# In the fourth layer, POOL copies a tile's row numbers and weights one tile later

## The chip, the cores and the metric

The kernel runs on one core of a Trainium2 chip. The metric is the device time of one execution in microseconds; lower is better.

## The reference, cut to what matters

A stream `x` of 4 x 512 tokens with 512 channels passes four layers. Each adds the output of a feed-forward part to it; the input of that part is mixed first by a scan over the sequence. The layers are a mixture of 17 experts with packed 4-bit weights, one of 64 experts, a dense float8 one, and again one of 64 experts. The change lies in the last, whose core is:

```python
probs = jax.nn.softmax(x @ router_w.T, axis=-1)
wts, idx = jax.lax.top_k(probs, 8)          # 8 of 64 experts for each token
pos = jnp.arange(R) - starts[e_s]           # place within the expert
valid = pos < 64                            # an expert takes 64 rows at most
xg = zeros((64, 64, 512)).at[e_s, pos_c].add(where(valid, x[tok_s], 0))
h = silu(xg @ w1.T) * (xg @ v1.T)           # 64 x 192 for each expert
y = h @ w2.T                                # 64 x 512 for each expert
out = zeros((T, D)).at[tok_s].add(y[e_s, pos_c] * weight)
```

So there are 64 tiles of 64 rows, one for each expert, and each tile's 64 result rows are multiplied by their weights and added to the output rows of their tokens. Several experts add to the same token.

## The kernel before

The kernel is a row of stages with barriers between them. The last one is `tiles_stage` with the name `tiles3`; it begins after a stage (`chain_stage`) that wrote the 64 tiles' rows to `l3_x_rows` in DRAM, each row with its token's number and its weights behind its 512 values, and wrote the residual stream to `out_rows`, the kernel's output.

`tiles_stage` goes through the tiles n = 0 to 63 with a ring of RING = 4 buffers for everything. The program writes out the first 8 steps and the last ones; between them runs a loop whose body holds 4 steps. In step n each engine does this, always in this order:

- SP (queue of loads): the gate and up weights `wgu` of tile n (L1357), its rows `xg` (L1360), the down weights `wd` of tile n-2 (L1371). The load of `xg` of tile n waits until the row numbers and weights of tile n-4 have been copied out of the same buffer (semaphore `facts_kept`, L1359). SP takes its loads strictly in this order, so what stands behind `xg` waits too.
- PE: turns `xg` of tile n+1 (`turn_x`, L1432), 8 matmuls for gate and up of tile n (L1444), turns the middle of tile n-2 (L1453), 4 matmuls for the down projection of tile n-3 (L1462).
- ACT and DVE: copies, silu, the product `mid` (L1539) and, on DVE, `y` of tile n-3 times its weights `share` (`keep_y`, L1547). `keep_y` needs `share` of its own tile.
- POOL: `facts(n)` and `add(n-3)`. `facts` copies a tile's row numbers `ids` (L1391) and weights `share` (L1392) out of `xg`; it waits for the tile's load, for the add of the tile that used the buffers four tiles earlier (`summed`) and for that tile's `y`. `add` issues an indirect DMA (L1398) that adds the 64 rows `y` to `out_rows` at the rows in `ids`. Two adds may touch the same token, so each waits until the one before has landed:

```python
after(pool, summed, 16 * d.n)
s.apart(pool, y_kept, d.n + 1)
pool.indirect_dma_start(sums, ..., y[d.j][:, :], None, compute_op=ALU.add).then_inc(summed, 16)
```

`back(k)` is the tile k before. `apart` is a wait of its own instruction (L56) with a semaphore increment behind it (L57); `after` is a plain wait (L66).

Of the kernel before, what the change touches and what calls it, by code (L numbers as in the profile page):

```python
# [62 lines left out]
def after(eng, sem, value):  # L63

    if not isinstance(value, int) or value > 0:
        eng.wait_ge(sem, value)  # L66
# [1201 lines left out]
def ring_steps(eng, body, tiles, lag, beside=False):  # L1268

    def side_turn(turn):
        for h in range(2):
            for j in range(RING):
                body(Tile(2 * turn + h, j), turn, h)

    done = 2
    if beside:  # L1280
        side_turn(0)
        with eng.Fori(1, TILES // 2 - 1) as turn:
            side_turn(turn)
        side_turn(TILES // 2 - 1)
        done = TILES
    else:
        for n in range(done * RING):
            body(Tile(n // RING, n % RING), None, None)
    rounds = (tiles - 1) // RING
    with eng.Fori(done, rounds) as q:  # L1290
        for j in range(RING):
            body(Tile(q, j), None, None)
    for n in range(rounds * RING, tiles + lag):
        body(Tile(n // RING, n % RING), None, None)


def tiles_stage(nc, name, r, dtype, inner, ident, x_rows, y_rows, gu_dram, d_dram, planned=None,
# [9 lines left out]
    T, n_t = r.tile, r.tiles  # L1307
# [4 lines left out]
    with Stage(nc, name) as s:  # L1312
# [30 lines left out]
        @block.sync  # L1343
        def _(sp):
            if side:
                side.begin_sync(sp)

            def step(t, turn, h):
                if t.exists(n_t):
                    if planned:  # L1350
                        e, at, fresh = planned.load_of(sp, t.n)
                        after(sp, gu_done, t.n - RING + 1)
                        sp.dma_start(whole(wgu, at), gu_dram[bass.ds(e, 1), :, :].rearrange("e p n -> (e p) n"), cond=fresh)\
                          .then_inc(gu_in[t.j], 16)
                    else:
                        after(sp, gu_done, t.n - RING + 1)
                        sp.dma_start(whole(wgu, t.j), gu_dram[bass.ds(t.n, 1), :, :].rearrange("e p n -> (e p) n")).then_inc(gu_in[t.j], 16)  # L1357
                    if sums is not None:
                        after(sp, facts_kept, 2 * (t.n - RING + 1))  # L1359
                    sp.dma_start(xg[t.j][:, :], x_rows[bass.ds(t.n * T, T), :]).then_inc(xg_in[t.j], 16)  # L1360

                d = t.back(2)
                if d.exists(n_t):
                    if planned:
                        e, at, fresh = planned.load_of(sp, d.n)
                        after(sp, y_done, d.n - RING + 1)
                        sp.dma_start(whole(wd, at), d_dram[bass.ds(e, 1), :, :].rearrange("e p n -> (e p) n"), cond=fresh)\
                          .then_inc(down_in[d.j], 16)
                    else:
                        after(sp, y_done, d.n - RING + 1)  # L1370
                        sp.dma_start(whole(wd, d.j), d_dram[bass.ds(d.n, 1), :, :].rearrange("e p n -> (e p) n")).then_inc(down_in[d.j], 16)  # L1371
                if turn is not None:
                    side.sync(sp, turn, h, t.j)
            ring_steps(sp, step, n_t, 2, beside=side is not None)

        @block.gpsimd
        def _(pool):
            def products(t):

                pool.wait_ge(chain, 2 * t.n + 2)  # L1380
                pool.tensor_tensor(sil[t.j][:, :], den[t.j][:, :], gu[t.j][:, 0:inner], ALU.mult).then_inc(gated, 1)  # L1381
                pool.wait_ge(gated, t.n + 1)
                after(pool, m_turned, t.n - RING + 1)
                pool.tensor_tensor(mid[t.j][:, :], sil[t.j][:, :], gu[t.j][:, inner:], ALU.mult).then_inc(mid_done, 1)

            def facts(t):

                after(pool, summed, 16 * (t.n - RING + 1))
                after(pool, y_kept, t.n - RING + 1)
                s.apart(pool, xg_in[t.j], 16 * (t.q + 1))  # L1390
                pool.tensor_copy(ids[t.j][:, :], xg[t.j][:, DIM:DIM + 1].bitcast(INT32)).then_inc(facts_kept, 1)  # L1391
                pool.tensor_copy(share[t.j][:, :], xg[t.j][:, bass.ds(DIM + 1 + t.n, 1)]).then_inc(facts_kept, 1)  # L1392

            def add(d):

                after(pool, summed, 16 * d.n)
                s.apart(pool, y_kept, d.n + 1)
                pool.indirect_dma_start(sums, bass.IndirectOffsetOnAxis(ap=ids[d.j][:, :], axis=0), y[d.j][:, :], None,  # L1398
                                        compute_op=ALU.add).then_inc(summed, 16)

            def step(t, turn, h):
                if low and t.exists(n_t):
                    products(t)
                d = t.back(3)
                if sums is not None:
                    if t.exists(n_t):
                        facts(t)
                    if d.exists(n_t):
                        add(d)
                elif d.exists(n_t):  # L1410
                    pool.wait_ge(y_kept, d.n + 1)
                    pool.dma_start(y_rows[bass.ds(d.n * T, T), :], y[d.j][:, :]).then_inc(y_out[d.j], 16)  # L1412
                if turn is not None:
                    side.gpsimd(pool, turn, h, t.j)

            if side:
                side.begin_gpsimd(pool)
            ring_steps(pool, step, n_t, 3, beside=side is not None)
            if sums is not None:
                pool.wait_ge(summed, 16 * n_t)  # L1420
                return
            for j in range(RING):
                pool.wait_ge(y_out[j], 16 * ((n_t + RING - 1 - j) // RING))
# [582 lines left out]
```

## Time and profile before

| | us |
|---|---|
| runs of the kernel, median (lowest to highest) | 4028.63 (4017.82 to 4031.26) |
| the profiled execution, its time | 4027.86 |
| its span in the profile | 4026.1 |
| first and last add of the fourth layer, start | 3537.09 and 4015.98 |

The span is from the first instruction to the last, the time is that of the whole execution, 1.8 us more. All times below are microseconds from the span's start. The fourth layer's tiles stage fills the last 13% of it. There the mean TensorE clock granted was 0.85 of full between 3570 and 3980.

### The profile page before, as it was taken

Reading aid. Unit: us, or ns where it says so; the run is one execution under the profiler, and the core shown is the slowest. Engines: PE = TensorE matmul, PEld = TensorE weight load, DVE = VectorE, ACT = ScalarE, POOL = GpSimd, SP = SyncE. Lnnn points to the kernel's source line nnn. Section 1 sums busy time; section 2 is a strip of 40 time slices with the busy share of each in tenths; the row PEclk is TensorE's granted clock in tenths of the full one; section 3 lists DMA queues with packets and bytes.
Section 4 is the critical chain, followed back from the end, with each engine's and each line's share of the span. In section 5 each row is a group of like instructions: output and inputs, shape, how many; then the busy total and the mean of one; then the engine's idle time right before and its main releaser. Section 6 shows DMA issues by size and latency. Waiting matters only on the chain. (4 is left out here: it accounts for less than half of the span.)

```text
span 4026.1 us, 45043 instructions
## 1 busy us (share of the span) xinstructions
PE 2099.5 (52%) x8359; PEld 1104.5 (27%) x8360; DVE 2276.1 (57%) x3312; ACT 1065.4 (26%) x1937; POOL 1718.1 (43%) x1938
## 2 busy tenths in 40 slices
PE   0000012288788789992321157777344445387776
PEld 0000002144444445551111033333222223232222
DVE  6568873177777774114576467887577777311111
ACT  0010000143433432110101056666344444211110
POOL 0005542544444442005327546665667776322222
PEclk9999995599888989996655589999766666688888
DMA  8786766523232333215743255545642221276654
GB/s 213 172 181 136 152 171 266 195 84 115 91 120 94 120 107 133 70 57 143 252 174 119 84 184 180 166 153 164 164 124 76 69 55 29 62 211 180 183 175 125
DMA packets 229969, 558.46 MB, mean 139 GB/s; under 512 B 75261, under 2 KB 100478, under 8 KB 222596
## 3 DMA queue, kind: packets, MB, share of 16 engines
q1 hardware_dynamic: 144868, 317.70, 25.1%
q0 software_dynamic: 60976, 187.20, 15.9%
q10 hardware_dynamic: 24048, 52.70, 5.5%
q8 instruction: 28, 0.46, 0.0%
q14 instruction: 49, 0.40, 0.0%
HBM read 636.95 MB, written 289.52 MB: 230 GB/s over the span
## 5 line engine op out<-in xcount | busy, mean ns | idle before, releaser
L1444 PE MATMUL tiles_ps_g<-tiles_wgu,tiles_xgT 128*128 (+1 forms) x2056 | 722.3, 494 | 5.0 <-DVE tiles_mid L1539 2.2
L1462 PE MATMUL tiles_ps_y<-tiles_wd,tiles_midT 128*128 (+2 forms) x1222 | 509.7, 534 | 5.5
L1444 PEld LDWEIGHTS tiles_ps_g<-tiles_wgu,tiles_xgT 128*128 128x128 f32 (+2 forms) x2056 | 322.7, 164 | 254.9 <-issue 167.2
L1795 POOL TENSOR_TENSOR all_hT<-all_hT 128x512 f32<-128x512 f32 x192 | 245.6, 1300 | 304.9 <-DVE all_hT L1753 301.1
L1486 ACT ACTIVATE tiles_xgT<-tiles_ps_x 128x512 bf16<-128x512 bf16 (+2 forms) x353 | 196.7, 557 | 555.3 <-PE tiles_ps_x L1432 544.7
L1412 POOL DMA_DIRECT2D l_y_rows<-tiles_y x289 | 168.5, 583 | 366.9 <-DVE tiles_y L1550 347.2
L732 POOL DMA_INDIRECT l_x_rows<-send_rows,send_picked x208 | 212.8, 1023 | 140.5 <-DVE send_picked L700 77.4
L1444 PE MATMUL tiles_ps_u<-tiles_wgu,tiles_xgT 128*128 x776 | 266.4, 486 | 0.0
L1536 DVE RECIPROCAL tiles_den<-tiles_den 128x192 bf16<-128x192 bf16 x192 | 259.8, 1353 | 6.6
L1432 PE MATMUL tiles_ps_x<-all_ident,tiles_xg 128*128 128x128 f32 (+1 forms) x644 | 101.1, 287 | 307.6 <-DMA tiles_xg<-l_x_rows 167.1
L1539 DVE TENSOR_TENSOR tiles_mid<-tiles_sil,tiles_ps_g 64x192 f32<-64x192 f32 x64 | 22.2, 346 | 356.3 <-ACT tiles_sil L1498 341.1
L1462 PEld LDWEIGHTS tiles_ps_y<-tiles_wd,tiles_midT 128*128 128x128 f32 (+2 forms) x1222 | 170.0, 150 | 172.5 <-issue 148.6
L503 PE MATMUL route_ps_lgT<-all_hT,route_gw 128*16 (+3 forms) x64 | 37.1, 734 | 317.7 <-DMA route_gw<-in_l_router 317.7
L1432 PEld LDWEIGHTS tiles_ps_x<-all_ident,tiles_xg 128*128 128x128 f32 (+1 forms) x644 | 75.0, 157 | 419.2 <-issue 418.8
L1381 POOL TENSOR_TENSOR tiles_sil<-tiles_den,tiles_gu 128x192 bf16<-128x192 bf16 x192 | 104.0, 542 | 193.1 <-DVE tiles_den L1536 190.1
L921 POOL DMA_INDIRECT l_x_rows<-chain_rows,chain_picks x128 | 149.1, 1165 | 78.1 <-DVE chain_run L1216 40.3
L1444 PEld LDWEIGHTS tiles_ps_u<-tiles_wgu,tiles_xgT 128*128 128x128 f32 x776 | 149.1, 192 | 105.9 <-issue 5.7
L1737 DVE RECIPROCAL all_hT<-all_hT 128x512 f32<-128x512 f32 x48 | 160.9, 3353 | 7.4 <-DVE all_hT L1735 5.9
L1498 ACT ACTIVATE tiles_sil<-tiles_ps_g 128x384 f32<-128x384 f32 (+1 forms) x161 | 68.3, 424 | 363.4 <-PE tiles_ps_g L1444 202.6
L1432 PE MATMUL tiles_ps_x<-all_ident_bf,tiles_xg 128*128 128x128 bf16 x768 | 76.2, 223 | 161.3 <-DMA tiles_xg<-l_x_rows 95.9
L1391 POOL COPY tiles_ids<-tiles_xg 64x1 int32<-64x1 int32 x64 | 11.3, 177 | 349.1 <-DMA out_rows<-tiles_y,tiles_ids 319.6
L1539 DVE TENSOR_TENSOR tiles_mid<-tiles_sil,tiles_ps_u 128x384 f32<-128x384 f32 x97 | 53.1, 548 | 187.8 <-ACT tiles_sil L1498 187.8
(304 smaller groups left out, 4513.9 us busy)
## 6 DMA issues: line engine op xcount, KB each, us to landing
tiles_wgu<-l_gate_up SPq DMA_DIRECT2D x97, 1536.0 KB
tiles_wd<-l_down SPq DMA_DIRECT2D x97, 768.0 KB
tiles_wgu<-l_gate_up_bf SPq DMA_DIRECT2D x192, 384.0 KB
l_x_rows<-route_zeros SPq DMA_DIRECT2D x24, 2048.0 KB, 29.1
tiles_wgu<-in_l_gate_up SPq DMA_DIRECT2D x64, 768.0 KB
tiles_wd<-l_down_bf SPq DMA_DIRECT2D x192, 192.0 KB
l_gate_up<-unpack_gate_up_out ACTq DMA_DIRECT2D x68, 384.0 KB
tiles_xg<-l_x_rows SPq DMA_DIRECT2D x97, 256.0 KB, 3.1
```

The lines of the kernel that those rows point to most:

```text
L732: pool.indirect_dma_start(x_rows, off, rows[j][:, :], None).then_inc(sent[j], 16)
L921: pool.indirect_dma_start(x_rows, bass.IndirectOffsetOnAxis(ap=picks[i % 3][:, k:k + 1], axis=0), rows[i % 3][:, :], None, bounds_check=r_ ...
L1381: pool.tensor_tensor(sil[t.j][:, :], den[t.j][:, :], gu[t.j][:, 0:inner], ALU.mult).then_inc(gated, 1)
L1412: pool.dma_start(y_rows[bass.ds(d.n * T, T), :], y[d.j][:, :]).then_inc(y_out[d.j], 16)
L1432: last = pe.transpose(ps_x[:, kt, :], xg[t.j][:, kt * P:(kt + 1) * P], ident[0:T, 0:T])
L1444: last = pe.matmul(ps[b][:, 0:hi - lo], xgT[t.j][:, kt, :], home(wgu, at, kt)[:, lo:hi], start=kt == 0, stop=kt == CT - 1)
L1462: last = pe.matmul(ps_y[t.j % 2][:, :], midT[t.j][:, c, :], home(wd, at, c), start=c == 0, stop=c == IC - 1)
L1486: act.activation(xgT[t.j][:, :, :], ps_x[:, :, :], ACT.Copy).then_inc(x_kept, 1)
L1536: dve.reciprocal(den[t.j][:, :], den[t.j][:, :]).then_inc(chain, 1)
L1539: dve.tensor_tensor(mid[t.j][:, :], sil[t.j][:, :], ps_u[b][:, u_at:u_at + inner], ALU.mult).then_inc(mid_done, 1)
L1737: dve.reciprocal(self.df, self.df).then_inc(self.finish, 1)
L1795: add = lambda a, b: pool.tensor_tensor(a, a, b, ALU.add).then_inc(self.sums, 1)
```

## The change

In `step` of POOL, the copies `facts` are made for tile n-1 in step n, no longer for tile n. The order within the step stays: first the copies, then the add of tile n-3. `exists` is false for the tile -1 in the first step and true for tile 63 in step 64.

```diff
@@ -1403,8 +1403,9 @@
                     products(t)
                 d = t.back(3)
                 if sums is not None:
-                    if t.exists(n_t):
-                        facts(t)
+                    f = t.back(1)
+                    if f.exists(n_t):
+                        facts(f)
                     if d.exists(n_t):
                         add(d)
                 elif d.exists(n_t):
```

The diff moves rows on POOL alone; only the line numbers behind L1403 shift by one. In what follows the semaphores carry the names of the stages that used their numbers first: here `unpack_gate_up_loaded1` is `summed`, `tiles0_gated` is `y_kept`, and the four `route0_...` are the loads of `xg` into the four buffers. POOL's rows at the start of the stage before the change, up to the third add:

```order
L1391 COPY tiles_ids<-tiles_xg 64x1 [waits route0_experts_out]
L1392 COPY tiles_share<-tiles_xg 64x1
L1391 COPY tiles_ids<-tiles_xg 64x1 [waits route0_experts_in]
L1392 COPY tiles_share<-tiles_xg 64x1
L1398 DMA out_rows<-tiles_y,tiles_ids 2112x512 [waits tiles0_gated]
L1391 COPY tiles_ids<-tiles_xg 64x1 [waits route0_ids,unpack_gate_up_loaded1,tiles0_gated]
L1392 COPY tiles_share<-tiles_xg 64x1
L1398 DMA out_rows<-tiles_y,tiles_ids 2112x512 [waits unpack_gate_up_loaded1,tiles0_gated]
```

The same place with the change:

```order
L1391 COPY tiles_ids<-tiles_xg 64x1 [waits route0_experts_out]
L1392 COPY tiles_share<-tiles_xg 64x1
L1398 DMA out_rows<-tiles_y,tiles_ids 2112x512 [waits tiles0_gated]
L1391 COPY tiles_ids<-tiles_xg 64x1 [waits route0_experts_in]
L1392 COPY tiles_share<-tiles_xg 64x1
L1398 DMA out_rows<-tiles_y,tiles_ids 2112x512 [waits unpack_gate_up_loaded1,tiles0_gated]
```

The copies of tile 3 (`route0_experts_in`) stood ahead of the first add and now stand behind it; those of each later tile likewise move behind one add more, and with that the wait on `summed` in them asks for an add that is one older.

POOL's rows at the end of the stage before the change:

```order
L1391 COPY tiles_ids<-tiles_xg 64x1 [waits route0_experts_in,unpack_gate_up_loaded1,tiles0_gated]
L1392 COPY tiles_share<-tiles_xg 64x1
L1398 DMA out_rows<-tiles_y,tiles_ids 2112x512 [waits unpack_gate_up_loaded1,tiles0_gated] x4
L35 UNCONDITIONAL_BRANCH [waits unpack_gate_up_loaded1]
```

And with the change:

```order
L1391 COPY tiles_ids<-tiles_xg 64x1 [waits route0_experts_in,unpack_gate_up_loaded1,tiles0_gated]
L1392 COPY tiles_share<-tiles_xg 64x1
L1398 DMA out_rows<-tiles_y,tiles_ids 2112x512 [waits unpack_gate_up_loaded1,tiles0_gated] x3
L35 UNCONDITIONAL_BRANCH [waits unpack_gate_up_loaded1]
```

The copies of tile 63 now stand behind the add of tile 60, and three adds follow them, no longer four.

## Rows read from the trace of the kernel before

**Rows 1.** The page, the chain that ended last, by line
```profile
DMA out_rows<-tiles_y,tiles_ids 9%; DMA tiles_xg<-l_x_rows 1%; PE tiles_ps_g L1444 0%; PE tiles_ps_y L1462 0%; POOL tiles_ids L1391 0%; POOL tiles_share L1392 0%; POOLq L57 0%; DVE tiles_y L1547 0%; PE tiles_ps_x L1432 0%; POOLq L1392 0%; POOLq L66 0%; POOL out_rows L1398 0%; POOLq L56 0%; SPq L1357 0%; POOLq L1290 0%
```

**Rows 2.** Waits from 3490 to the end: total us, times, longest
```profile
POOL tiles_ids L1391 <- DMA out_rows<-tiles_y,tiles_ids: 319.6, 60, 6.6
...
PE tiles_ps_x L1432 <- DMA tiles_xg<-l_x_rows: 130.2, 51, 31.0
```

**Rows 3.** POOL in order of time: the adds of tiles 4, 57 and 63
```profile
3562.07 1.43 POOL L1398 DMA_INDIRECT out_rows<-tiles_y,tiles_ids  x1 [0.54 <-issue]
...
3988.51 1.42 POOL L1398 DMA_INDIRECT out_rows<-tiles_y,tiles_ids  x1 [0.54 <-issue]
...
4015.98 1.40 POOL L1398 DMA_INDIRECT out_rows<-tiles_y,tiles_ids  x1 [3.08 <-DMA out_rows<-tiles_y,tiles_ids]
```

**Rows 4.** The chain in the loop: start us, us, what
```profile
3801.01 7.84 DMA out_rows<-tiles_y,tiles_ids
...
3809.07 0.12 POOL tiles_ids L1391
...
3809.32 0.52 issue
...
3810.07 7.35 DMA out_rows<-tiles_y,tiles_ids
```

**Rows 5.** The chain at the end, adds of tiles 60 and 61
```profile
4002.54 3.74 DMA out_rows<-tiles_y,tiles_ids
...
4007.09 3.61 DMA out_rows<-tiles_y,tiles_ids
```

**Rows 6.** The loads on SP's queue in the same period as rows 4
```profile
3809.50 0.48 SPq L1360 DMA_DIRECT2D tiles_xg<-l_x_rows  x1
...
3810.18 0.44 SPq L1371 DMA_DIRECT2D tiles_wd<-in_l_down  x1
...
3810.81 0.34 SPq L1357 DMA_DIRECT2D tiles_wgu<-in_l_gate_up  x1
```

**Rows 7.** Half microseconds of it: last PEclk, DMA share, GB/s
```profile
3810.00:3810.50 0.50, 0.09 (x1) 0.00 (x0) 0.16 (x1) 0.00 (x0) 0.43 (x1) 1.00 0.00 0
...
3815.00:3815.50 0.50, 0.50 (x2) 0.12 (x1) 0.00 (x0) 0.00 (x0) 0.00 (x0) 0.50 1.06 242
...
3816.50:3817.00 0.50, 0.50 (x2) 0.14 (x1) 0.00 (x0) 0.00 (x0) 0.00 (x0) 0.71 0.08 12
```

**Rows 8.** The chain at the first four adds
```profile
3537.09 5.35 DMA out_rows<-tiles_y,tiles_ids
...
3543.47 4.50 DMA out_rows<-tiles_y,tiles_ids
...
3548.99 5.77 DMA out_rows<-tiles_y,tiles_ids
...
3555.77 5.28 DMA out_rows<-tiles_y,tiles_ids
```

**Rows 9.** Stretches: PE, PEld, DVE, ACT, POOL busy; PEclk, DMA share, GB/s
```profile
3540.00:3562.00 22.00, 22.00 (x79) 8.33 (x78) 4.56 (x9) 3.60 (x12) 5.46 (x11) 1.00 0.91 266
3570.00:3980.00 410.00, 320.84 (x922) 116.13 (x921) 55.84 (x103) 46.98 (x155) 87.75 (x151) 0.85 0.61 181
```

**Rows 10.** PE in order of time: two starts of a step, then the loop
```profile
3540.61 0.46 PE L1432 MATMUL tiles_ps_x<-all_ident,tiles_xg 64*128 64x64 f32 x4
...
3545.82 0.46 PE L1432 MATMUL tiles_ps_x<-all_ident,tiles_xg 64*128 64x64 f32 x4
...
3812.76 0.43 PE L1432 MATMUL tiles_ps_x<-all_ident,tiles_xg 64*128 64x64 f32 x4 [2.67 <-DMA tiles_xg<-l_x_rows]
3813.12 4.49 PE L1444 MATMUL tiles_ps_g<-tiles_wgu,tiles_xgT 128*64 128x384 f32 x8
...
3821.48 2.79 PE L1444 MATMUL tiles_ps_g<-tiles_wgu,tiles_xgT 128*64 128x384 f32 x8
```

**Rows 11.** DVE in order of time: a tile's `y`
```profile
3826.61 0.74 DVE L1547 TENSOR_SCALAR tiles_y<-tiles_ps_y,tiles_share 64x512 f32<-64x512 f32 x1 [1.51 <-PE tiles_ps_y L1462]
```

## The prediction

> **What bounds the kernel now.** I read the page's chain of work that ended last first. It consists almost only of the indirect DMA that adds a tile's rows to the output: 9% of the span [rows 1]. The waits of the last stage say the same from POOL's side: before the copies of the row numbers it waited 319.6 us, in 60 pieces, for the add before to land [rows 2]. The adds form one line, because each may start only when the last has landed. POOL in order of time gives the pace: add 4 starts at 3562.07, add 57 at 3988.51, so 53 periods of 426.44 / 53 = 8.05 us, and add 63 at 4015.98 [rows 3]. Nothing else is as long in a period: PE is busy 320.84 us in the 410 us between 3570 and 3980, some 51 tiles, thus 6.3 us for each, and the DMA engines have a share of 0.61, or 4.9 us [rows 9]. PE's own waits for `xg` (130.2 us, [rows 2]) come out of the same line: SP may load `xg` only after POOL's copies.
>
> One period in the chain [rows 4]: the add of 3801.01 lands 7.84 us later, at 3808.85; then come both copies (from 3809.07), 0.52 us of issue behind them, and the next add starts at 3810.07. So between landing and next start lie 1.22 us, and the rest, here 7.84 and next 7.35 us, is flight. The flight is the big part, and it is not a constant: at the end, with few loads about, it is 3.74 and 3.61 us [rows 5].
>
> **Why the flight is long.** SP's loads of the period start at 3809.50 (`xg`), 3810.18 (`wd`) and 3810.81 (`wgu`): SP takes them in a row once the copies let `xg` go, and the copies stand directly ahead of the add [rows 6]. In half microseconds nothing moves before 3810.50; up to 3815.5 the engines are full, and near 3817 all but idle [rows 7]. The add lands at 3810.07 + 7.35 = 3817.42, just after that block of loads ends. So every add of the loop flies together with its period's three loads and lands behind them; afterwards the engines stand idle until the next copies. In the first four periods the loads were timed by PE instead, and although the engines had a share of 0.91 there [rows 9], the flights were 5.35, 4.50, 5.77 and 5.28, mean 5.22 us [rows 8]. A busier DMA with shorter flights: what counts is when the loads start relative to the add.
> The Trainium skill (DMA: Bandwidth & Descriptors, Queues, rings and completion order) says that a completion's increment lands only after every earlier write of that engine, across its queues; by that rule too, loads ahead of an add hold it back and loads behind it do not. The landing just behind the block agrees; the sums below don't use the rule.
>
> **What the change does, part by part.** No instruction is added or dropped. (1) The two copies leave the line. They are now made right after an add was issued, during its flight of over 3.6 us, and ask for an add that landed a period ago. In the tail, where an add follows a landing with no copies between, the gap is 4007.09 - (4002.54 + 3.74) = 0.81 us [rows 5]. In the loop a register calculation may stay behind the wait; bounds are 0.81 and today's 1.22, I take 0.85. This saves 0.37 us a period in the loop. In the periods written out ahead of and behind the loop the add starts 0.54 us after the copies [rows 3], in the loop some 0.75 (3809.32 to 3810.07, [rows 4]); the gap with copies is thus about 1.0 there and the saving 0.2 us, in each of 8 periods.
>
> (2) SP's loads move relative to the add. The copies can begin once POOL is through with issuing, 1.43 us [rows 3], and with some tenths for the waits and copies SP starts `xg` at about 2.2 us behind the add's start, where it now starts 0.57 us ahead of it (3809.50 against 3810.07). That is 2.8 us later, and `wd` and `wgu` behind it, in SP's order, at 2.9 and 3.5. Their bytes come 1.0 us after the issue (3810.50 against 3809.50), thus from 3.2 us on. An add alone is through at 3.6 to 3.7. So the add flies ahead of its own period's loads and meets only the rest of the last period's.
>
> (3) Who waits for the later `xg`? PE turns tile n+7 in the step that ends with the down projection of tile n+3. `xg` is issued 2.2 us behind add n and was taken up by PE 3.26 us after its issue (3812.76 - 3809.50), a full-clock step is 5.2, and `y` takes 0.74 [rows 11] and some tenths more: 11.7 us. Add n+3 comes three periods after add n: 24 us now, 17.7 at a period of 5.9. The delay of 2.8 us is covered as long as the period is over 3.9 us; without that cover it would cost up to 2.8 us once in three tiles. DVE's `keep_y` needs the copies of its own tile, three steps older: hidden as well. In the ramp, the copies of tile 3 stand behind add 0, at 3539 where the load of tile 7 now starts at 3536; PE wants it about 3545.8, hidden too.
>
> (4) The new period. It is 0.85 us plus a flight, with two floors. PE's step at full clock is 3545.82 - 3540.61 = 5.21 us [rows 10]. The DMA engines need 4.9 us a tile. For the flight I have two ways. The mean of the four unlocked ones, 5.22, gives 6.07. The other is a balance: the loads of the last period begin at 3.2 - P on this add's clock and take about 4.7 us, so they end at 7.9 - P; the add has then 1.6 us of its own, about 0.5 for the start of its own loads and 0.35 to report: a flight of 10.35 - P. P = 0.85 + 10.35 - P gives 5.6. I take 5.9, between 5.6 and 6.07.
>
> The clock helps: PE idles some 2.67 us before a step now and then runs the 8 matmuls of gate and up at the half level (0.50 in [rows 7]), 4.49 us where 2.79 do at full clock [rows 10]. At 5.9 the idle time is 0.7 us, and the stretch without any idle time had the full clock [rows 9].
>
> **The sum.** Loop: 53 x (8.05 - 5.9) = 114.0. Ramp and tail: 8 x 0.2 = 1.6. Together 115.6 us less on the profiled execution's 4027.86: 3912.3. That execution stands 0.8 us under the median of the runs, which changes nothing: 3912 us, or -2.9%.
>
> **The rivals.**
> (A) The flights stay long. The loads keep colliding with an add, if not with their own then with the next, and only the copies leave: 53 x 0.37 + 1.6 = 21 us, 4007 us. For it: the same bytes have to move, and the loop's mean flight is 8.05 - 1.22 = 6.83 us over 53 periods. Against it: the flights of [rows 8]. The Trainium skill (same page and section) has each DMA engine take turns between its queues, a packet at a time. By that an add would share with whatever is there, ahead or behind, which speaks for this rival and its 4007 us; the trace has both, landings behind the block and the shorter ones. Chance 0.15.
> (B) PE becomes the bound before the floor of its full clock is reached, because it goes on falling to the half level: its 6.3 us busy a tile plus some 0.5 us of waiting is 6.8; 53 x 1.25 + 1.6 = 68 us, 3960 us. For it: the clock of 0.85 [rows 9]. Against it: the idle time that precedes the half level shrinks. Chance 0.16, for a period of 6.6 to 7.6 for any cause.
> (C) Slower. The add meets the rest of the last period's loads and the loads of its own, and lands behind both. If each flight were as long as the longest I read, 7.84, the period would be 8.69: 53 x 0.64 = 34 us more, 4060. It decides once the mean flight is over 8.05 - 0.85 = 7.2 us. Against it: with a period over 8 us the last loads are long done when the add is issued, so that the add would be alone in front; the mechanism removes its own condition. Chance 0.06.
> (D) No change: POOL's copies wait for something new, or the gap behind a landing stays and the flights too. The copies' waits are all on older things, so there is little for it: 4028 us, 0.04.
>
> **How the numbers follow.** The forecast, a period of 5.2 to 6.6 us (the PE floor, and the longest unlocked flight 5.77 + 0.85), runs from 3877 to 3949 us and has 0.59. With B (0.16) that is 0.75; to leave out no more than 2 in 10 the range must take in A: 3876 to 4008 us. What this kernel's measurement can tell from no change is about 0.3%, 12 us. A, B and the forecast are all more than that faster: 0.90; within it 0.04; slower 0.06.
>
> **What will show it.** In the profile after, the copies start some 1.8 us behind each add and the gap between landing and next add is 0.8 to 0.9 us, with the idle time of POOL before L1398 and no longer before L1391. SP starts `xg` 2 us or more behind the add. The flights in the loop have a mean near 5 us, the DMA share rises from 0.61 to over 0.8, and the clock between 3570 and 3880 from 0.85 towards 1. If the gap shrinks but the flights stay at 6.8 and more, step 2 was wrong; if POOL waits for `y` (L1547), step 3 was, or the PE floor is higher than I think.

## The result, and the profile after

| | before | after |
|---|---|---|
| median of the runs, us | 4023.23 (4 runs) | 3899.80 (4 runs, 3896.31 to 3900.55) |
| profiled execution, us | 4027.86 | 3896.31 |
| first to last add of the fourth layer, us | 478.9 | 349.7 |

The ratio of the two medians is 0.969, its 95% interval 0.9668 to 0.9713. The forecast was 3912 us, the range 3876 to 4008.

The waits from 3490 to the end in the changed kernel (total us, times, longest), which answer to [rows 2]:

```profile
POOL out_rows L1398 <- DMA out_rows<-tiles_y,tiles_ids: 240.2, 63, 6.6
...
PE tiles_ps_x L1433 <- DMA tiles_xg<-l_x_rows: 52.6, 19, 31.2
```

The wait for a landing stands ahead of the add itself (L1398) and no longer ahead of the copies, and it is 79 us less than the 319.6 of before. PE's waits for `xg` fell from 130.2 to 52.6 us, of which 31.2 are the first tile's.

POOL in order of time (start us, us, engine, line, in brackets the idle time ahead), the adds of tiles 4, 57 and 63, against [rows 3]:

```profile
3557.37 1.43 POOL L1398 DMA_INDIRECT out_rows<-tiles_y,tiles_ids  x1 [2.87 <-DMA out_rows<-tiles_y,tiles_ids]
...
3855.36 1.42 POOL L1398 DMA_INDIRECT out_rows<-tiles_y,tiles_ids  x1 [3.00 <-DMA out_rows<-tiles_y,tiles_ids]
...
3884.22 1.40 POOL L1398 DMA_INDIRECT out_rows<-tiles_y,tiles_ids  x1 [3.01 <-DMA out_rows<-tiles_y,tiles_ids]
```

53 periods take 297.99 us, 5.62 each instead of 8.05. One period and a half of POOL and SP's queue in order of time, against [rows 4] and [rows 6]:

```profile
3698.74 1.42 POOL L1398 DMA_INDIRECT out_rows<-tiles_y,tiles_ids  x1 [4.71 <-DMA out_rows<-tiles_y,tiles_ids]
...
3699.68 0.68 POOL L1391 COPY tiles_ids<-tiles_xg 64x1 int32<-64x1 int32 x1
3699.80 0.68 POOL L1392 COPY tiles_share<-tiles_xg 64x1 f32 x1
...
3700.66 0.50 SPq L1360 DMA_DIRECT2D tiles_xg<-l_x_rows  x1
...
3701.46 0.34 SPq L1371 DMA_DIRECT2D tiles_wd<-in_l_down  x1
3702.07 0.34 SPq L1357 DMA_DIRECT2D tiles_wgu<-in_l_gate_up  x1
3703.39 1.43 POOL L1398 DMA_INDIRECT out_rows<-tiles_y,tiles_ids  x1 [2.91 <-DMA out_rows<-tiles_y,tiles_ids]
```

The copies start 0.94 us behind the add and the load of `xg` 1.92 us behind it, where it stood 0.57 us ahead. The same place in the chain (start us, us, what):

```profile
3698.74 3.77 DMA out_rows<-tiles_y,tiles_ids
...
3702.63 0.53 issue
...
3703.39 7.17 DMA out_rows<-tiles_y,tiles_ids
...
3711.43 3.73 DMA out_rows<-tiles_y,tiles_ids
```

The first add lands at 3702.51 and the next starts 0.88 us later. Flights are mostly short (here 3.77 and 3.73) and long (7.17) by turns; over the 53 periods their mean is 4.75 us, the gap's 0.87. The long one started with three loads just issued (3700.66 to 3702.07); the short one behind it came when the next three, from 3705.31 on, had had six microseconds.

The whole loop has this pattern. The load of `xg` behind an add starts 1.77 to 1.94 us after it in every period, so what varies is how long the last load of `xg` had been under way when an add started. For the 16 adds with less than 3.0 us the mean flight is 5.53 us, for the 14 with more than 4.2 us it is 3.80.

The stretch of the loop (PE, PEld, DVE, ACT, POOL busy, PEclk, DMA share, GB/s), against the second of [rows 9]:

```profile
3557.37:3844.02 286.65, 272.57 (x921) 102.06 (x920) 55.89 (x103) 46.30 (x154) 89.14 (x153) 0.98 0.95 260
```

The DMA engines have a share of 0.95 instead of 0.61, PE is busy 95% of the time at a clock of 0.98 instead of 0.85. Both resources that stood idle between the blocks of loads are now nearly full.

Where the 131.6 us between the two profiled executions come from: loop 426.44 - 297.99 = 128.5; ramp (add 0 to add 4) 24.98 - 22.80 = 2.2; tail (add 57 to 63) 27.47 - 28.86 = -1.4; behind the last add -0.3; and 2.5 because the first add came earlier (3534.57 against 3537.09). This last is no effect of the change: among the programs below, none with an edit ahead of the layer, the first add starts anywhere from 3521 to 3537, and in two executions of the changed kernel itself at 3534.57 and 3525.62. So the experiments are judged by the time from first to last add of their profiled execution, with the runs beside it. Each such time is one execution: the two of the changed kernel agree within 0.7 us, those of e8 differ by 17.

### The profile page after: what moved, and what is told of

Its sections match the earlier page's. It is cut to its first block and busy times, and to the rows that moved or that the text cites. A ratio compares the mean times of both kernels' runs of the same rounds, so it can differ in the third digit from the quotient of the medians.

```text
span 3894.6 us, 45069 instructions
## 1 busy us (share of the span) xinstructions
PE 2052.0 (53%) x8359; PEld 1091.7 (28%) x8360; DVE 2271.9 (58%) x3312; ACT 1064.5 (27%) x1937; POOL 1726.1 (44%) x1938
## 5 line engine op out<-in xcount | busy, mean ns | idle before, releaser
L1445 PE MATMUL tiles_ps_g<-tiles_wgu,tiles_xgT 128*128 (+1 forms) x2056 | 677.0, 470 | 5.5 <-DVE tiles_mid L1540 2.8
L1445 PEld LDWEIGHTS tiles_ps_g<-tiles_wgu,tiles_xgT 128*128 128x128 f32 (+2 forms) x2056 | 310.4, 158 | 228.5 <-issue 141.7
L1398 POOL DMA_INDIRECT out_rows<-tiles_y,tiles_ids x64 | 91.3, 1426 | 259.8 <-DMA out_rows<-tiles_y,tiles_ids 240.2
```

The costliest lines, as they stand in the source:

```text
L1445: last = pe.matmul(ps[b][:, 0:hi - lo], xgT[t.j][:, kt, :], home(wgu, at, kt)[:, lo:hi], start=kt == 0, stop=kt == CT - 1)
```

## The experiments

The two theories. **Theory 1**: the flight of an add is set by when the period's loads start relative to it, and the change gains because it puts them behind. **Theory 2**: it gains because the copies, and their wait, leave POOL's line of adds.

| kernel | first to last add, us | period, us | mean flight, us | gap, us | median of runs, us |
|---|---|---|---|---|---|
| before | 478.9 | 8.05 | 6.78 | 1.23 | 4016 to 4023 |
| after | 349.7 | 5.62 | 4.75 | 0.87 | 3899.8 |
| e1: copies behind, loads ahead | 465.0 | 7.66 | 6.79 | 0.87 | 4001.6 |
| e5: copies ahead, loads behind | 362.3 | 5.84 | 4.59 | 1.25 | 3901.1 |
| e2: copies ahead, loads 0.5 us later | 441.3 | 7.34 | 6.11 | 1.23 | 3980.7 |
| e3: copies two tiles later | 449.2 | 7.26 | | | 3979.5 |
| e4: waits of the add swapped | 350.3 | 5.58 | 4.79 | 0.79 | 3901.2 |
| e6: before, gate and up load a quarter | 326.1 | 5.21 | | | 3866.2 |
| e7: after, the same cut | 326.1 | 5.22 | | | 3862.7 |
| e8: written out, waits of the add swapped | 335.2; 352.4 | 5.42; 5.66 | | | 3876.3; 3877.3 |
| e9: POOL's steps written out, no more | 354.7 | 5.66 | 4.76 | 0.82 | 3894.4 |
| after, again | 350.4 | 5.61 | 4.74 | 0.87 | 3888.1 |

Flights are the pieces of the chain from add 4 to 56, all 53 of them but for the kernel before (50) and e9 (48); where the adds are no longer the chain, no mean is given. Behind each time measured below stands in brackets its ratio to the kernel before, run beside it, with the 95% interval.

**e1, the loads ahead of an add again.** The changed kernel, with one wait more on SP:

```diff
-                        after(sp, facts_kept, 2 * (t.n - RING + 1))
+                        s.apart(sp, facts_kept, 2 * (t.n - RING + 1))
+                        after(sp, summed, 16 * (t.n - 6))
                     sp.dma_start(xg[t.j][:, :], x_rows[...]).then_inc(xg_in[t.j], 16)
```

> The changed kernel, but SP's load of a tile's rows also waits until the add of the tile seven earlier has landed. The copies stay out of POOL's line, the loads start again just ahead of an add. Theory 1 (what lengthens a flight is that the period's loads start ahead of the add and not behind it): flights go back to about 6.8 us, the period is 6.8 + 0.85 = 7.65 us, 53 periods of 2.0 us more than the changed kernel's 5.62, so about 3900 + 107 = 4007 us, as if only the copies had left the line. Theory 2 (the flight follows only from how much is moved, and the gain came from the copies no longer standing in the line): the period stays below 6.2 us and the time at 3900 to 3930 us.

Measured: 4001.6 us (0.9943, 0.9922 to 0.9964). POOL and SP's queue in order of time:

```profile
3706.13 0.48 SPq L1361 DMA_DIRECT2D tiles_xg<-l_x_rows  x1
...
3706.83 1.42 POOL L1399 DMA_INDIRECT out_rows<-tiles_y,tiles_ids  x1 [6.21 <-DMA out_rows<-tiles_y,tiles_ids]
...
3707.77 0.69 POOL L1392 COPY tiles_ids<-tiles_xg 64x1 int32<-64x1 int32 x1
```

The load of `xg` stands 0.70 us ahead of the add, the copies 0.94 behind it: the lines of the changed kernel with the loads of the old one. The flight is back at 6.79 us and the period 7.66 where 7.65 was expected. The copies' place alone is worth 478.9 - 465.0 = 13.9 us: in the loop 426.44 - 405.94 = 20.5, of which the ramp and the tail gave back some 6.6.

**e2, the loads behind the add, first try.** The kernel before; POOL increments a semaphore behind the instruction of the add (`pool.sem_inc(issued, 1)`), and SP waits for `issued` of the tile seven earlier, as in e1 for `summed`.

> The kernel before, with its copies still ahead of the add and in POOL's line, but SP's load of a tile's rows also waits until POOL has issued the add of the tile seven earlier. Only the time of the loads relative to the add is moved. Theory 1: flights fall to the changed kernel's 4.7 us or so, the gap of 1.22 us stays, the period is about 6.0 us and the time 3900 + 53 x 0.37 = 3920 us. Theory 2: the copies are in the line as before, so the time stays at 4023 us or is worse by the later loads.

Measured: 3980.7 us (0.9886, 0.986 to 0.9913), between the two theories. The profile shows that the edit did not do what it was for:

```profile
3704.47 0.51 SPq L1361 DMA_DIRECT2D tiles_xg<-l_x_rows  x1
3704.50 1.42 POOL L1399 DMA_INDIRECT out_rows<-tiles_y,tiles_ids  x1 [0.78 <-issue]
```

SP starts `xg` together with the add, not 1.4 us or more behind its start: the increment does not wait for the add's 1.42 us. The loads moved from 0.57 us ahead to 0.03 ahead, and even that half microsecond took the mean flight from 6.78 to 6.11 us and 37.6 us off the layer.

**e5, the loads behind the add, with a copy as the marker.** The kernel before; behind each add POOL copies one column of a constant to a spare buffer and increments `issued` with it:

```diff
                 pool.indirect_dma_start(sums, ..., compute_op=ALU.add).then_inc(summed, 16)
+                s.apart(pool, issued, d.n - RING + 1)
+                pool.tensor_copy(spare[d.j][:, :], ident[0:T, 0:1]).then_inc(issued, 1)
```

> The kernel before with its own copies still ahead of the add, in POOL's line; POOL makes one spare copy of a constant behind each add, and SP's load of a tile's rows also waits for the one behind the add of the tile seven earlier. So the loads start about 1.9 us behind the add, as in the changed kernel (the last try moved them by 0.5 us only and gave a period of 7.34). Theory 1 (the loads' time relative to the add sets the flight): mean flight 4.75 us as in the changed kernel, gap 1.23, period 5.98, time 3900 + 53 x 0.36 = 3919 us. Theory 2 (the copies must leave the line): 3980 us or more.

Measured: 3901.1 us (0.9719, 0.9696 to 0.9742). In order of time:

```profile
3702.99 0.18 POOL L1393 COPY tiles_ids<-tiles_xg 64x1 int32<-64x1 int32 x1 [3.64 <-DMA out_rows<-tiles_y,tiles_ids]
...
3704.10 1.43 POOL L1400 DMA_INDIRECT out_rows<-tiles_y,tiles_ids  x1 [0.81 <-issue]
3705.04 0.69 POOL L1403 COPY tiles_spare<-all_ident 64x1 f32<-64x1 f32 x1
3705.90 0.48 SPq L1362 DMA_DIRECT2D tiles_xg<-l_x_rows  x1
```

The copies are where they were, with the whole gap of 1.25 us, and `xg` starts 1.80 us behind the add. The flight is 4.59 us, and the layer takes 362.3 us. With e1 this makes a full square: the loads' place is worth 478.9 - 362.3 = 116.6 us with the copies in the line and 465.0 - 349.7 = 115.3 without; the copies' place 13.9 and 12.7 us. Theory 1 holds for nine tenths of the gain, theory 2 for one. The 115 us are far beyond what single executions differ by; the 13 us are not, and rest on the gap, which is 1.23 or 1.25 us with the copies in the line and 0.87 without. (That this kernel's whole time is as low as the changed one's comes from its first add, at 3521, 13 us earlier.)

**e6 and e7, a shorter block of loads.** From the fifth tile on, `wgu` gets only its first quarter, 192 of 768 KB, and the rest keeps old values; e6 has this in the kernel before, e7 in the changed one.

```diff
-                        sp.dma_start(whole(wgu, t.j), gu_dram[bass.ds(t.n, 1), :, :]...)
+                        sp.dma_start(home(wgu, t.j, 0), gu_dram[bass.ds(t.n, 1), :, 0:2 * inner]...)
```

> The kernel before, with the gate and up load of each tile from the fifth on cut to its first quarter (192 of 768 KB; the other three quarters keep old values, so the result differs). The loads start as before, just ahead of the add, but the block is 0.59 MB shorter, 2.0 us at 300 GB/s. If an add lands behind the block, the flight falls from 6.8 to 4.8 us, the period to 6.0 and the time to 4023 - 108 = 3915 us. If flights are long for another reason than the block (the add's own cost, its rows in DRAM), the time falls by less than 30 us.

> The changed kernel with the same cut of the gate and up loads (the result differs). In the changed kernel the DMA engines have a share of 0.95 and PE is busy 95%. If the DMA engines bound it, the period falls from 5.62 to PE's step of 5.21 us and not further: 3900 - 53 x 0.41 = 3878 us, with flights near 3.7 us and POOL waiting for y. If POOL's line of adds bounds it for itself, the period falls to 3.7 + 0.87 = 4.6 us at most as far as PE lets it, which again gives 5.2; if neither, it stays at 3900 us.

Measured: 3866.2 us (0.9623, 0.9598 to 0.9647) and 3862.7 us (0.9618, 0.9596 to 0.964). Both layers take 326.1 us. The stretches from add 4 to add 55, e6:

```profile
3553.16:3819.23 266.07, 266.07 (x919) 100.31 (x918) 55.54 (x102) 46.01 (x153) 88.10 (x153) 1.00 0.69 167
```

And e7:

```profile
3557.89:3824.22 266.33, 266.33 (x920) 100.45 (x919) 55.54 (x102) 46.02 (x153) 89.01 (x153) 1.00 0.72 167
```

PE is busy all the time at full clock, and the period is its step, 5.22 us. With less to load the change is worth nothing: the copies in the line, and the loads ahead of the add, cost something only while the block of loads is long. e6 gained more than expected (157 us against 108): SP no longer waits for POOL's copies (191.7 us between 3565 and 3825 in the kernel before, L1360) but for PE (165.6 us in e6, L1375), so all three loads start at PE's pace. That makes e6 more than a cut in size: near 3704, for example, `wd` starts at 3702.84, `wgu` at 3703.72 and `xg` at 3704.33, all ahead of the add at 3704.47, where the kernel before had only `xg` ahead. So here a short block of loads ahead of the add did no harm; how much of e6's gain is the size and how much the earlier start is not separated. e7 was expected at 53 x 0.41 = 21.7 us under the changed kernel and is 349.7 - 326.1 = 23.6 us under it in the layer. Its profiled execution took 3875.3 us, as expected, but its median is 15 us under the 3878 expected; the chip accounts for some 7, as the kernel before had a median of 4016.1 there and not 4023.2, and the rest is open. The 23.6 us are what the size of the loads still costs the changed kernel.

**e3, the copies two tiles later.** `f = t.back(2)` in place of `t.back(1)`.

> The changed kernel with the copies made two tiles later and not one. The loads come a whole period later still. By the reckoning of the prediction (step 3) a tile's y is there 11.7 us after the copies' period began and its add is due two periods later, 11.2 us at 5.62: the cover is just gone, the period becomes 5.85 to 6.2 us and the time 3912 to 3930 us, with POOL's add waiting for y (L1548) in many periods. The rival, that there is more slack than reckoned: 3900 us, no waits for y.

Measured: 3979.5 us (0.9888, 0.9867 to 0.9909). Of the 129.2 us gained in the layer 99.5 are lost, much more than expected. POOL waits for `y`:

```profile
POOL out_rows L1398 <- DVE tiles_y L1548: 353.0, 61, 21.9
```

The chain over two periods (start us, us, what):

```profile
3701.51 0.12 POOL out_rows L1398
...
3703.42 3.75 DMA tiles_xg<-l_x_rows
...
3707.31 0.43 PE tiles_ps_x L1433 x4
3707.74 4.42 PE tiles_ps_g L1445 x8
3712.16 0.24 PE tiles_ps_m L1454 x2
3712.41 1.87 PE tiles_ps_y L1463 x4
...
3714.52 0.75 DVE tiles_y L1548
...
3716.06 0.12 POOL out_rows L1398
```

PE in order of time in the same two periods:

```profile
3707.31 0.43 PE L1433 MATMUL tiles_ps_x<-all_ident,tiles_xg 64*128 64x64 f32 x4 [2.35 <-DMA tiles_xg<-l_x_rows]
...
3707.67 4.49 PE L1445 MATMUL tiles_ps_g<-tiles_wgu,tiles_xgT 128*64 128x384 f32 x8
```

From add to add two later it is 14.55 us: 1.91 to the load, 3.89 until PE has it, 6.97 of PE, 0.99 to the end of `y`, 0.79 to the add. The reckoning of the prediction's step 3 had 11.7: it took the full clock for the matmuls of gate and up (2.8 us, where here they take 4.42 at a granted clock of 0.61 between 3707.70 and 3712.10, after PE had waited 2.35 us), 3.26 us for the load and no gap behind `y`. One tile later there are three periods to cover it, 16.9 us at 5.62, and in the changed kernel POOL waited for `y` only at its first add: the other 63 are the 63 waits for a landing in the first view of the result.

**e4, e8, e9: what the gap consists of.** e4 has the waits of the changed kernel's add in the other order, each an instruction of its own. e9 has POOL's steps of the layer written out in place of the loop, and the waits as they were. e8 has the steps written out too, and the waits in the other order, the one for the landing now `after` and so on the indirect DMA itself. Its edit of the waits:

```diff
-                after(pool, summed, 16 * d.n)
                 s.apart(pool, y_kept, d.n + 1)
+                after(pool, summed, 16 * d.n)
```

> The changed kernel with the two waits of an add in the other order, first for y and then for the last add's landing, both as instructions of their own. If the 0.5 us of issue between landing and the next add come from what stands behind the first wait, the gap falls from 0.88 to 0.4 to 0.6 us and the period to 5.35 us, where the DMA engines' need is a floor (share 0.95 of 5.62 now): 3886 us. If the gap is the cost of starting the indirect DMA whatever stands ahead, or the DMA engines are the bound already, the time stays within 0.3% of 3900 us.

> The changed kernel with POOL's steps of the fourth layer all written out, so that its waits are for constants, and with the wait for the last add's landing directly on the indirect DMA. The gap falls from 0.87 us to 0.3 to 0.6 if it is the way through the instructions between landing and issue. With flights as now the period would be 5.2 us; the DMA engines' need of 0.95 x 5.62 = 5.34 us is the floor: 3900 - 53 x 0.28 = 3885 us. If the shorter gap is given back as a longer flight, because the loads are what fills the time, the time stays within 0.3% of 3900 us.

> The changed kernel with POOL's steps of the fourth layer written out, its waits in their old order (landing of the last add first, then y as an instruction of its own). If the gain of the version with the wait on the indirect DMA itself came from where the wait stands, this one gains nothing or little: first to last add 345 to 350 us. If it came from constants in place of registers, it gains the same: 335 us.

> The same program as e8_unrolled_waits, beside the changed kernel on one chip: first to last add 335 us as before, 14 us less than the changed kernel, so a time some 14 us or 0.35% lower. Less than 5 us would make it a difference of chips or of what runs ahead of the layer.

> The changed kernel itself, to compare with on the same chip: 0.969 of the kernel before, first to last add 350 us.

e4: 3901.2 us (0.9702, 0.968 to 0.9723), the gap 0.79 instead of 0.87 and the time no different: most of the gap is a piece of issue of 0.5 us in which the engine waits for nothing that the profile shows, and it is there in either order. e9: 3894.4 us (0.9691, 0.9677 to 0.9704), nothing gained (the changed kernel on the same chip took 3888.1). e8: 3876.3 us (0.9656, 0.9633 to 0.9679), and again 3877.3 us (0.9644, 0.9629 to 0.9659) beside the changed kernel's 3888.1 (0.9677, 0.9662 to 0.9693). In medians e8 is 10.8 us faster on the same chip, about the 0.3% that can be told from nothing, and the two intervals just miss each other. Its five runs spread from 3869.6 to 3896.6 us, and its two profiled executions differ by 17 us in the layer (335.2 and 352.4). So e8 is probably the best version, by some tenths of a per cent; its gain is not shown beyond doubt, and its cause stays open.

## Why the prediction was right

1. **What bounds the kernel, and why the flight is long: right.** e1 gives the flight of 6.8 us back by the loads' place alone, e5 takes it away by the loads' place alone, and e6 by a shorter block that also starts earlier. Shown for this layer: an add pays for the long block of loads that starts shortly ahead of it. The changed kernel's own flights, 5.53 us with less than 3.0 us since the last load of `xg` and 3.80 with more than 4.2, say the same. Not shown is by what rule an engine serves the two queues; the forecast did not need it.
2. **The copies leave the line: right, and mis-sized a little.** The gap was forecast at 0.85 us and measured at 0.87. The 21 us for it are 20.5 in the loop by e1, but 13.9 over the layer. For ramp and tail the sum had 1.6 us; they gave 2.2 - 1.4 = 0.8.
3. **The loads 2.8 us later: nearly, by two misses that offset each other.** `xg` starts 1.92 us behind the add and not 2.2. POOL's copies begin 0.94 us behind the start of the indirect DMA and do not wait for its 1.43 us, where 1.8 was forecast; but each takes 0.68 us and not the 0.18 it took in the line.
4. **The cover for `y`: right in its outcome, wrong in its sum.** The changed kernel waited for `y` at its first add alone, but e3 measured 14.55 us where 11.7 was reckoned. By e3's sum the cover lasts down to a period of 14.55 / 3 = 4.9 us, or, with the gate and up matmuls at the 2.8 us of full clock, 12.9 / 3 = 4.3, and not 3.9.
5. **The period: 5.62 us, forecast 5.9.** This is the term that was mis-sized, 53 x 0.28 = 15 us of the sum, and it is nearly all of what the forecast is off from the profiled execution (3912.3 against 3896.3). Of the two ways to it the balance (5.6) came out and the mean of the four flights of [rows 8] (6.07) was too high. The balance took the flight as steady, and it is not: the periods run from 4.41 to 8.39 us. But P = 0.85 + 10.35 - P says, for a period and the one before it, that the two add up to 11.2 us, steady or not; in the trace pairs of neighbours add up to 9.85 to 13.77, on average 11.27. So it holds for the mean and only roughly for each pair. By its own terms the band's lower end, at a period of 5.2, is 3875 us and not 3877; nothing hangs on it.
6. **The floors.** PE's 5.21 us is the floor that e6 and e7 run at. The need of the DMA engines was taken as 4.9 us, their share of 0.61 over 8.05 us; in the changed kernel 0.95 of 5.62 is 5.34 us for the same bytes. So the share for given bytes is no constant, and 4.9 was not shown to be a need. Whether 5.34 is one is not shown either; the forecast and the measured period lie above both, so the time did not turn on it.
7. **Clock and share: right.** 0.85 to 0.98, and 0.61 to 0.95.

Rival A (4007 us) was the picture of e1, 4001.6 us: it is what moving only the copies gives. Rival B did not come: the clock rose to 0.98 and PE's step stayed at 5.2 us. Rival C, slower, was seen nowhere.

## What to carry to other kernels

Where a small chained DMA shares the engines with large loads, look at which of the two is started first in each period: loads released just ahead of it made each link 2 us longer here (6.78 us against 4.75), and left the engines idle between the blocks of loads. A copy that frees a buffer also starts the next load, so moving it moves the load; see what that load collides with before counting the copy's own time. And check how far a step may be put off by the length of the whole loop that comes back to it, at the clock that its waits will cause.

## What the runs showed of the hardware

A 64x1 copy on POOL took 0.18 us alone. Written behind an indirect DMA it started 0.94 us after the start of that 1.43 us instruction, so beside it, and took 0.69 us (changed kernel, e1, e5). A semaphore increment written behind the indirect DMA came about at its start: in e2 the load that waited for it started 0.03 us ahead of the add. From the landing of one indirect DMA to the start of the next it took 0.79 to 0.88 us, whichever wait stood first. The executions profiled here, of programs that differ only in the fourth layer, reached its first add up to 16 us apart, 3521 to 3537 us after the start, and two of the same program were 9 and 10 us apart (the changed kernel, e8).
